# The last head group's attention in pairs of heads, with smaller inverse-sum pieces and another engine for its output weights

**Profiler page.** One profiled execution on the slowest core, in us unless ns is written; L12 is line 12 of the kernel. 1 busy time (PEld: TensorE's weight loads), 2 busy tenths in 40 slices (PEclk: granted clock), 3 DMA queues, 4 the chain that ended last, 5 costly groups with the idle time before them and its releaser, 6 DMA issues. The chain is left out here.

```text
span 707.5 us, 12227 instructions
## 1 busy us (share of the span) xinstructions
PE 696.7 (98%) x4081; PEld 591.2 (84%) x4081; DVE 547.0 (77%) x1175; ACT 393.6 (56%) x602; POOL 297.4 (42%) x150
## 2 busy tenths in 40 slices
PE   8999999999999999999999999999999999999997
PEld 7888888888888888888888888879989898989976
DVE  5988578658748857866875884767999999999984
ACT  4564454535546446345553654653867676767752
POOL 3354223404504503331350440200288887888762
PEclk9999999999999999999999999999999999999999
DMA  9702022021001102202102100871677888787710
GB/s 324 269 21 76 1 74 74 0 74 59 15 19 63 66 0 74 74 0 74 59 15 74 59 0 0 315 311 61 236 273 300 314 312 329 300 333 300 279 57 16
DMA packets 20293, 93.77 MB, mean 133 GB/s; under 512 B 2608, under 2 KB 3760, under 8 KB 11440
## 3 DMA queue, kind: packets, MB, share of 16 engines
q1 hardware_dynamic: 20272, 93.50, 35.6%
HBM read 93.17 MB, written 0.33 MB: 132 GB/s over the span
## 5 line engine op out<-in xcount | busy, mean ns | idle before, releaser
L1468 POOL TENSOR_TENSOR wqo_lo<-wqo_raw,wqo_hi 128x2048 fp32r<-128x2048 f32 x15 | 69.6, 4643 | 192.2 <-ACT wqo_hi L754 163.4
L1132 DVE TENSOR_TENSOR pt_lo<-bank,pt_hi 128x512 fp32r<-128x512 f32 x128 | 87.7, 690 | 51.4 <-ACT pt_hi L828 50.8
L828 ACT ACTIVATE pt_hi<-bank 128x512 fp32r<-128x512 f32 x128 | 75.6, 598 | 57.0 <-PE bank L520 57.0
L1455 POOL TENSOR_TENSOR k_lo<-rope_a,k_hi 128x512 fp32r<-128x512 f32 x32 | 42.7, 1336 | 104.3 <-ACT k_hi L772 104.3
L1501 POOL TENSOR_TENSOR w_out_lo<-w_out_sb,w_out_hi 128x2048 fp32r<-128x2048 f32 x16 | 73.4, 4589 | 21.6 <-ACT w_out_hi L941 21.6
L1093 DVE CUSTOM_DVE_ANT_0 probs<-bank,mask_sb 128x512 f32<-128x512 f32 x128 | 82.0, 686 | 0.1
L520 PEld LDWEIGHTS bank<-ident_r,probs_r 128*128 128x128 f32 x512 | 55.7, 140 | 19.5 <-DVE pt_lo L1132 5.8
L1506 POOL TENSOR_TENSOR w_gate_lo<-w_gate_sb,w_gate_hi 128x2048 fp32r<-128x2048 f32 x14 | 64.7, 4619 | 16.7 <-ACT w_gate_hi L933 16.7
L818 ACT ACTIVATE probs<-probs,neg_max 128x2048 f32<-128x2048 f32 x31 | 61.9, 2003 | 0.8 <-DVE neg_max L1083 0.8
L612 PE MATMUL bank<-xnT,w_hs_sb 128*128 128x128 f32 x512 | 60.6, 277 | 0.0
L520 PE MATMUL bank<-ident_r,probs_r 128*128 128x128 f32 x512 | 57.8, 237 | 1.5 <-DVE pt_lo L1132 1.5
(11 more groups left out here) (197 smaller groups left out, 1722.7 us busy)
## 6 DMA issues: line engine op xcount, KB each, us to landing
w_hs_sb<-in_w_hs SPq DMA_DIRECT2D x16, 1024.0 KB, 4.9
w_out_sb<-in_w_out SPq DMA_DIRECT2D x16, 1024.0 KB, 6.7
w_gate_sb<-in_w_gate SPq DMA_DIRECT2D x16, 1024.0 KB, 4.9
wqo_raw<-in_wq SPq DMA_DIRECT2D x8, 1024.0 KB, 4.7
wqo_raw<-in_wo SPq DMA_DIRECT2D x8, 1024.0 KB, 4.8
decay<-decay_rows SPq DMA_DIRECT2D x16, 512.0 KB, 6.9
ctx_raw<-in_ctx_t SPq DMA_DIRECT2D x3, 1024.0 KB, 10.8
wk_raw<-in_wk SPq DMA_DIRECT2D x8, 256.0 KB, 2.6
```

Source lines behind the costliest of these rows:

```text
L828: act.activation(pt_hi[t % 3], ring_b[(t + 1) % 2][:, :], ACT.Copy).then_inc(s["pt_hi_ready"], 1)
L1132: dve.tensor_tensor(pt_lo[t % 3], ring_b[(t + 1) % 2][:, :], pt_hi[t % 3].bitcast(F32), ALU.subtract)\
L1468: pool.tensor_tensor(wqo_lo[:, :, :], wqo_raw[:, :, :], wqo_hi[:, :, :].bitcast(F32), ALU.subtract)\
```

**Old kernel.**

| what | value |
|---|---|
| time, median of 3 runs | 710.45 us (709.9 to 710.72) |
| span of the profiled execution | 707.5 us |
| busy: TensorE, VectorE, ScalarE, GpSimd | 98%, 77%, 56%, 42% |
| granted TensorE clock in all 40 slices | 9 tenths or more |
| pt_hi 128x512 on ScalarE, mean | 598 ns |
| pt_lo 128x512 on VectorE, mean | 690 ns |
| longest wait of TensorE after its first (2.4 us) | 1.2 us |

**Task.**

```python
# cross-attention of 128 queries over 2048 context rows, 32 query heads in 8 groups of 4
q = rope(q); k = rope(repeat(k, 4))
attn = softmax(q @ k.T / sqrt(128) + mask)          # per head: 128 x 2048
x = x + (attn @ v).reshape(128, 32 * 128) @ wo
# then a Mamba2 block and a quantized feed-forward on layer-normed x
x = x + mamba2(layernorm(x))
x = x + ffn(layernorm(x))
```

**Modification.** In the last group only, the 16 steps take two key tiles of two heads instead of one tile of four: steps 0 to 7 are heads 0 and 1, steps 8 to 15 heads 2 and 3, with a bank of their own each for the result. The first step waits for two exponentials instead of three and a quarter. Head 3's exponential stays in four blocks, now at steps 1, 3, 5 and 7. The inverse sums are formed for three heads at steps 2 to 6 and for the fourth at steps 8 to 10; their diagonals lie in the dead key weights; the spread is at step 12 instead of 14. Heads 0 and 1 are scaled, split and projected while heads 2 and 3 still run. The high part of the last output weights is copied by GpSimd instead of ScalarE. The 28 and 13 filler transposes around `attend` are gone.

```diff
--- before.py
+++ after.py
@@ -48,14 +48,14 @@
 NG = 8
 QG = 32
 PAIRS = (slice(0, KC // 2), slice(KC // 2, KC))
+HALF_STEPS = KT // 2
 HALVES = (slice(0, DM // 2), slice(DM // 2, DM))
 EPS = 1e-5
 LOWEST = -3.4028234663852886e38
-def sum_steps(last_head):
-    return (11, 12, 14, 15) if last_head else (1, 4, 7, 8)
+SUM_STEPS = (1, 4, 7, 8)
+LAST_SPREAD = 12
 def at_least(eng, sem, count):
@@ -234,6 +234,8 @@
         ring_a = bank[0:4]
         ring_b = bank[4:6]
         pv_bank, oq_bank = bank[6], bank[7]
+        last_pv_bank = [pv_bank, ring_a[1]]
+        last_diag_hi, last_diag_lo = wk_hi[:, :, :], wk_lo[:, :, :]
         first_v_bank = [bank[6], oq_bank, ring_a[0], bank[6]]
         first_v = [ctx_raw[:, b, 0, :] for b in range(KB - 1)]
         inv_sum, inv_lo = oq_bank[:, 0:HG], oq_bank[:, HG:2 * HG]
@@ -507,39 +509,37 @@
                     if h == 0:
                         transpose_v_block(g, KB - 1)
-            def transpose_probs(g, t, last_head):
+            def transpose_probs(g, t):
                 if t == 0:
-                    pe.wait_ge(s["probs_ready"], HG * (g + 1) - last_head)
+                    pe.wait_ge(s["probs_ready"], HG * (g + 1))
                     pe.wait_ge(s["v_lo_ready"], KB * (g + 1))
-                elif t >= 2:
-                    pe.wait_ge(s["pt_lo_ready"], KT * g + t - 1)
-                if last_head and t % 4 == 0:
-                    pe.wait_ge(s["last_exp"], t // 4 + 1)
+                else:
+                    if t >= 2:
+                        pe.wait_ge(s["pt_lo_ready"], KT * g + t - 1)
                 for h in range(HG):
                     last = pe.transpose(ring_b[(t + 1) % 2][:, h * P:(h + 1) * P].bitcast(F32R),
                                         probs_r[:, h, t * P:(t + 1) * P], ident_r[:, :])
                 last.then_inc(s["pT_mm"], 1)
-            def attend(g, last_head):
+            def spread_inverse_sums(hi, lo):
+                pe.matmul(oq_bank[:, :].rearrange("p (h t) -> p h t", h=HG), ones_r[:, :], hi, start=True, stop=False)
+                pe.matmul(oq_bank[:, :].rearrange("p (h t) -> p h t", h=HG), ones_r[:, :], lo, start=False, stop=True)\
+                    .then_inc(s["bcast_mm"], 1)
+            def attend(g):
                 for t in range(KT + 2):
-                    if t == 1 and not last_head:
+                    if t == 1:
                         pe.wait_ge(s["qT_lo_ready"], g + 2)
-                    if t == 2 and not last_head:
+                    if t == 2:
                         project_v_block(g + 1, 1)
                     if t < KT:
-                        transpose_probs(g, t, last_head)
-                    if t == sum_steps(last_head)[2]:
-                        if first_head(g) or not isinstance(g, int):
-                            pe.wait_ge(s["ones_r_ready"], 1)
+                        transpose_probs(g, t)
+                    if t == SUM_STEPS[2]:
+                        pe.wait_ge(s["ones_r_ready"], 1)
                         pe.wait_ge(s["diag_ready"], g + 1)
-                        pe.matmul(oq_bank[:, :].rearrange("p (h t) -> p h t", h=HG), ones_r[:, :], diag_hi[:, :, :],
-                                  start=True, stop=False)
-                        pe.matmul(oq_bank[:, :].rearrange("p (h t) -> p h t", h=HG), ones_r[:, :], diag_lo,
-                                  start=False, stop=True).then_inc(s["bcast_mm"], 1)
-                    if t == KT + 1 and not last_head:
+                        spread_inverse_sums(diag_hi[:, :, :], diag_lo)
+                    if t == KT + 1:
                         project_v_block(g + 1, 2)
                     if t >= 2:
                         j = t - 2
@@ -547,6 +547,59 @@
                         last = pairs(pv_bank[:, :], v_hi[:, j, :], v_lo[:, j, :], pt_hi[j % 3], pt_lo[j % 3],
                                      j == 0, j == KT - 1)
                 last.then_inc(s["pv_ready"], 1)
+            def last_transpose(u):
+                pair, tile = u // HALF_STEPS, 2 * (u % HALF_STEPS)
+                if u == 0:
+                    pe.wait_ge(s["probs_ready"], HG * (G - 1) + 2)
+                    pe.wait_ge(s["v_lo_ready"], KB * G)
+                elif u == HALF_STEPS:
+                    pe.wait_ge(s["probs_ready"], HG * G - 1)
+                    pe.wait_ge(s["last_exp"], KB)
+                if u >= 2:
+                    pe.wait_ge(s["pt_lo_ready"], KT * (G - 1) + u - 1)
+                for j in range(4):
+                    last = pe.transpose(ring_b[(u + 1) % 2][:, j * P:(j + 1) * P].bitcast(F32R),
+                                        probs_r[:, 2 * pair + j % 2, (tile + j // 2) * P:(tile + j // 2 + 1) * P],
+                                        ident_r[:, :])
+                last.then_inc(s["pT_mm"], 1)
+            def last_values(u):
+                pair, step = u // HALF_STEPS, u % HALF_STEPS
+                pe.wait_ge(s["pt_lo_ready"], KT * (G - 1) + u + 1)
+                for j in range(2):
+                    tile, cols = 2 * step + j, HALVES[j]
+                    last = pairs(last_pv_bank[pair][:, 0:DM // 2], v_hi[:, tile, :], v_lo[:, tile, :],
+                                 pt_hi[u % 3][:, cols], pt_lo[u % 3][:, cols], tile == 0, tile == KT - 1)
+                if step == HALF_STEPS - 1:
+                    last.then_inc(s["pv_ready"], 1)
+            def last_project_out(pair, half):
+                dst, cols = (oq_bank, bank[0])[half], HALVES[half]
+                pe.wait_ge(s["attn_lo_ready"], G + pair)
+                for h in (2 * pair, 2 * pair + 1):
+                    last = pairs(dst[:, 0:DM // 2], attn_hi[:, h, :], attn_lo[:, h, :], wqo_hi[:, h, cols],
+                                 wqo_lo[:, h, cols], h == 0, h == HG - 1)
+                if pair == 1:
+                    last.then_inc(s["o_half_mm"], 1)
+            def attend_last():
+                for u in range(KT):
+                    last_transpose(u)
+                    if u == LAST_SPREAD:
+                        pe.wait_ge(s["diag_ready"], G)
+                        spread_inverse_sums(last_diag_hi, last_diag_lo)
+                    if u >= 2:
+                        last_values(u - 2)
+                last_values(KT - 2)
+                pe.wait_ge(s["wo_lo_ready"], G)
+                last_project_out(0, 0)
+                last_values(KT - 1)
+                last_project_out(0, 1)
+                last_project_out(1, 0)
+                last_project_out(1, 1)
             def project_out(g):
                 pe.wait_ge(s["wo_lo_ready"], g + 1)
@@ -577,24 +630,14 @@
             with pe.Fori(0, G - 1) as g:
                 scores(g)
                 project_qk_and_first_v(g + 1)
-                attend(g, False)
+                attend(g)
                 transpose_v_block(g + 1, 0)
                 project_v_block(g + 1, 3)
                 transpose_v_block(g + 1, 1)
                 project_out(g)
                 transpose_v_block(g + 1, 2)
             scores(G - 1)
-            turn_identity(28, bank[4])
-            attend(G - 1, True)
-            turn_identity(13, bank[4])
-            pe.wait_ge(s["wo_lo_ready"], G)
-            for dst, cols in zip((oq_bank, bank[0]), HALVES):
-                for h in range(HG):
-                    pe.wait_ge(s["attn_lo_ready"], G + h // 2)
-                    last = pairs(dst[:, 0:DM // 2], attn_hi[:, h, :], attn_lo[:, h, :], wqo_hi[:, h, cols],
-                                 wqo_lo[:, h, cols], h == 0, h == HG - 1)
-                last.then_inc(s["o_half_mm"], 1)
+            attend_last()
             transpose_norm(2)
@@ -810,26 +853,32 @@
                                accum_out=block_max[:, h, b:b + 1]).then_inc(s["last_exp"], 1)
             def exps(g, last_head):
-                for h in range(HG):
+                for h in range(HG - last_head):
                     act.wait_ge(s["neg_max_ready"], HG * g + h + 1)
-                    if last_head and h == HG - 1:
-                        last_exp_block(0)
-                        continue
                     act.activation(probs[:, h, :], probs[:, h, :], ACT.Exp, bias=neg_max[:, h:h + 1],
                                    accum_out=row_sum[:, h:h + 1]).then_inc(s["probs_ready"], 1)
+            def last_attn_high(pair):
+                act.wait_ge(s["attn_out_ready"], G + pair)
+                act.activation(attn_hi[:, 2 * pair:2 * pair + 2, :].rearrange("p h t -> p (h t)"),
+                               probs[:, 1, 256 * pair:256 * (pair + 1)], ACT.Copy).then_inc(s["attn_hi_ready"], 1)
             def pt_high(g, last_head):
                 for t in range(KT):
                     if t == 2:
                         act.wait_ge(s["k_lo_ready"], KB * (g + (1 if last_head else 2)))
-                    if last_head and t % 4 == 2 and t // 4 < KB - 1:
-                        last_exp_block(t // 4 + 1)
+                    if last_head and t % 2 == 1 and t // 2 < KB:
```

(97 more changed lines are left out.)

**Outcome.** Change in run time: -0.47%.

The changed kernel took 707.14 us (706.21 to 707.47, 5 runs) beside 709.9 us (709.36 to 710.72, 5 runs) for the kernel before on the same chip: a ratio of 0.9953, 95% interval 0.9940 to 0.9966. (The 710.45 us of the table ahead is the median of the first three of those five.) That is 3.3 us less by the ratio, 2.8 by the medians. The profiled execution's span was 705.4 us beside 707.5.

A forecast was written before the change was run, and what follows sets the result against it. The prediction took TensorE, 98% busy, to bound the kernel. Start minus 2.5, steps minus 0.5, end minus 1.5 plus 0.2 summed to minus 4.3 us: 706.1 us expected, range 704.4 to 708.3.

The forecast's parts named there:

- The start: From the last scores to the first value matmul of the last attention: it comes near 457.1 instead of 459.61, minus 2.5 us.
- The steps: Sixteen value steps of the last attention, with spread and six output matmuls: about 17 us instead of 17.5, minus 0.5 us.
- the strongest way to a loss: TensorE idles without fillers; granted clock at 1.2 GHz over 7 us' worth of matmuls gives about 713 us; slower: chance 0.07.
- The second idle gap: Without fillers, TensorE idles 1 us near 474, after some 1.9 us near 455.
- ScalarE's exponentials at every second step: In the last attention's steps, head 3's exponentials fit ScalarE: 1.9 us of the 2.1 us for two steps.
- GpSimd's longer split of the last output weights: It starts near 447.6 and has until 473; the DMA queues are quiet by then.
- The end: After the last values: hand-over stays, second output matmul block shrinks from 24 to 12, minus 1.5 us; 0.2 us comes back.
- the queueing on VectorE: At the end, VectorE's add and statistics of two halves queue, giving back 0.2 us.

**Why the forecast of 706.1 us held, and where its sum was off.**

**Main cause.** The kernel became 0.47% faster (0.9953, interval 0.9940 to 0.9966) because the last attention starts its value matmuls 2.5 us sooner behind the scores: its first steps need two heads' exponentials instead of three heads' and a piece of the fourth's, so the first `pt_hi` (ScalarE's copy of the high part of the turned probabilities) comes straight behind the third exponential instead of behind that piece and the fillers. (The fillers alone held the first transposes of the old kernel by 0.8 us: without them they came 2.17 us behind the scores instead of 2.98.) With only that start put back, the fillers and the wait for the third exponential, the kernel took 708.63 us, ratio 0.9977. Its granted clock stayed full, and its trace was 2.5 us longer than that of the changed kernel with TensorE's idle gap filled, where the clock stays full too. The second part is the half of the output projection that runs ahead of the last values: with it put back at full clock, 707.17 us instead of 705.96, and 0.96 us in the trace. From this the change loses a part again: in the trace TensorE's clock falls behind an idle gap that the change itself opens, at a price of 1.5 us. With 14 filler transposes in that gap it took 705.96 us, ratio 0.9937, which is 1.1 us below the changed kernel by the ratios; their intervals overlap, and only two of the changed kernel's five executions show a mean clock below 1.000.

**The start, forecast minus 2.5 us: right.** First value matmul 5.31 us behind the scores before, 2.77 after: minus 2.54. The forecast said that head 2's exponential would end near 455.4 as before, since its maximum comes from VectorE, and that `pt_hi`, `pt_lo` and four transposes follow. So it was: the exponential waits 0.49 us for its maximum and ends at 455.7, and the gain is in what no longer waits behind it. But the maximum that the forecast named for this, at 455.33, is head 3's. Head 2's came at 453.17 in the kernel before, where ScalarE went from one exponential to the next without waiting, and at 453.54 in the changed one. With the gap filled, copying the high part of the output weights on ScalarE again changed the ratio by nothing (0.9937 both ways).

**The steps, forecast minus 0.5 us: this term missed.** From the first value matmul to the end of the last values, 17.5 us became 19.0 (457.44 to 476.45). The forecast's 17 us are not the sum of the terms it lists either: sixteen steps of 1.03 us, 0.46 and 0.74 are 17.7, and 17 comes out only if three of the sixteen are counted without transposes. Two things were mis-sized.
- The clock. The forecast held a fall of the granted clock to be the strongest way to a loss and left it out of the sum. It came in a smaller form than the 7 us that the forecast priced. TensorE issued nothing for 1.6 us near 456; from 458.27 to 461.96 the granted clock was 0.54 of full speed, mostly the 1.2 GHz level, and two steps took 3.69 us. With the gap filled the same two took 2.23 us. The whole stretch, from the scores to the end of the output projection, differs by 1.50 us. The fall also comes without narrow matmuls: the kernel before, without its 28 fillers, ran 6.8 us at 0.50 and took 711.59 us, 0.16% more (0.07 to 0.25). The second idle gap that the forecast named, 1 us near 474, came at 477.3 to 478.1 with 0.78 us, and the clock stayed at 1.00.
- The pace. At full clock a step took 1.08 us, not 1.03 (the old step took 1.06), so the removed stall only pays for the slower pace and the six output matmuls that now lie among the steps: 17.5 us with the gap filled, 17.5 before. With these six put back behind the last values, and the clock full, it was 17.0 us. So 0.5 us is what the removed stall of the inverse sums gives beyond the slower pace; no run put the inverse sums back alone. The changed kernel's TensorE timeline in a step at full clock shows where. The first value matmul behind four transposes takes 0.19 us of TensorE's time to the next, the others 0.12:

```profile
462.26 0.36 PE L395 MATMUL bank<-pt_hi,v_hi 128*128 128x256 f32 x1
462.45 0.28 PE L396 MATMUL bank<-pt_lo,v_hi 128*128 128x256 f32 x1
462.57 0.28 PE L397 MATMUL bank<-pt_hi,v_lo 128*128 128x256 f32 x1
```

The forecast took its 0.12 from a row of matmuls with no transposes among them. A step is 0.30 + 0.19 + 5 x 0.12 = 1.09.

The Trainium skill, page "TensorE: Matmul & The Clock Gate", section "What's actually happening", says that the array's clock is gated by recent activity, with 1.2 and 2.4 GHz as its two levels. The trace agrees: the narrow matmuls follow each other every 0.21 us at the lower level (459.25, 459.46, 459.68 in the changed kernel) and every 0.12 at the upper.

**ScalarE's exponentials at every second step: right.** Their 0.71 us pieces fitted; with the gap filled TensorE's matmuls wait for neither ScalarE nor VectorE in the steps (its weight loads wait 0.3 us once), and the first steps came 1.18, 1.15 and 1.08 us apart.

**GpSimd's longer split of the last output weights: right.** It ran from 448.04 to 454.68, and the weights were first used at 475.0. The DMA queues were quiet only from about 474 (busy share 0.04, and 1.05 from 470 to 472), but the subtraction's 4.66 us are hardly more than the 4.65 before.

**The end, forecast minus 1.5 plus 0.2: right.** The output matmuls behind the hand-over took 1.54 us instead of 2.95 (minus 1.4), the hand-over itself, from the last values to the first output matmul that needs heads 2 and 3, 1.66 instead of 1.75, and the layer norm came back 3.00 us after them instead of 2.93, so the queueing on VectorE gave back 0.1 and not 0.2. Put back, this early half cost 1.0 us and not 1.4, since its six early matmuls are work ahead of the hand-over: without them the last values ended 0.5 us earlier.

**The sum.** Forecast: minus 2.5 - 0.5 - 1.5 + 0.2 = minus 4.3. In the traces at full clock (gap filled): 23.48 - 27.51 = minus 4.0, and minus 0.63% in time, 4.5 us. As built, with the fallen clock: minus 2.5 in the trace, minus 3.3 us by the ratio. Most of the error of the forecast is the clock. In time the forecast of 706.1 us looks nearer than its sum: it started from 710.45 us, while the kernel before took 709.9 us in the comparison, so the forecast gain of 4.3 us stands against 3.3 us by the ratio and 2.8 by the medians. The two traces' own difference of 2.1 us is smaller than 2.5 because the scores ended 0.37 us later in the second: executions of the kernel before differed by 1.4 us within one comparison (709.6 to 711.0, 19 runs), so such stretches are to be measured from the end of the scores of the same trace.

What stays open: how the length of the idle and what lies around it decide whether the clock falls, and for how long. The two traces show 3.7 us after an idle gap of 1.6 us, and 6.8 us after gaps of 2.0 and 1.1 us. A gap of 1.07 us behind fillers, in the kernel before and in the one with the start put back, left the clock at 1.00. The gap of 1.6 us was only filled or left open, never varied, and in three of the changed kernel's five executions the mean clock of 1.000 shows no fall behind it.

**What to carry to other kernels.**

Where a reordering removes filler matmuls because the wait they covered is gone, look for the shorter wait that it leaves, and read the granted clock in windows of a few microseconds: here the page's row of 40 slices showed 9 in every slice while two steps ran at half speed. Splitting the last group by heads so that its first half needs half the exponentials paid in full here, 2.5 us, as nothing else fills TensorE there. Work pulled ahead of a hand-over pays only what it does not itself add in front of it: here 1.0 us of 1.4.

**What the hardware showed that was not expected.**

- Behind a TensorE idle of 1.6 us (455.5 to 457.1) the granted clock was still 1.00 until 458, fell to 0.50 within the next microsecond, and was back at 1.00 from 462, at a price of 1.5 us in the trace. The gap of 0.78 us before the second half of the output projection (477.3 to 478.1) left the clock at 1.00.
- GpSimd's one-operand copy of 128x2048 took 1.90 us, as long as ScalarE's (1.92), while its two-operand subtraction of the same size took 4.66. The Trainium skill, page "GPSIMD Engine Reference", section "Engine selection", has one-input operations there at roughly line rate and two-input ones about half as fast as VectorE; the first agrees with these rows, as far as ScalarE's equal time can show it. No run here has VectorE at that size; at 128x512 GpSimd's subtraction `k_lo` has a median of 1.29 us and VectorE's two-input `rope_a` 0.69, which agrees with the second.
